# Layernorm scaling on GpSimd, v split straight from PSUM, weight preparation in pieces, and a new step order in an attention kernel

**Trace summary.** How to read it: one execution, slowest core, us unless ns; L and a number is a source line. 1 busy time by engine, 2 the same in 40 slices (tenths; PEclk the granted TensorE clock), 3 DMA queues, 4 the chain that set the end, 5 groups by cost and what they waited for, 6 DMA issues and landing times. The chain is left out here.

```text
span 924.4 us, 13709 instructions
## 1 busy us (share of the span) xinstructions
PE 824.0 (89%) x4368; PEld 652.9 (71%) x4368; DVE 716.7 (78%) x1567; ACT 464.4 (50%) x1020; POOL 364.5 (39%) x377
## 2 busy tenths in 40 slices
PE   4689999999999999999999699999999999999952
PEld 3568887888888888888888467666666666666731
DVE  5779897898989979989888446967696767776575
ACT  2346565556565565656555255544454444444421
POOL 4535643465345642564430023513342333333331
PEclk9789999999999999999999899977797778777865
DMA  6000011001110111001000520000000000000001
GB/s 186 1 1 24 24 46 46 29 19 47 46 46 6 42 46 47 28 19 47 1 1 2 188 85 1 24 23 24 24 23 23 23 23 23 23 24 23 18 29 45
DMA packets 34569, 32.42 MB, mean 35 GB/s; under 512 B 3524, under 2 KB 34244, under 8 KB 34500
## 3 DMA queue, kind: packets, MB, share of 16 engines
q1 hardware_dynamic: 34500, 31.56, 10.7%
HBM read 16.88 MB, written 14.68 MB: 34 GB/s over the span
## 5 line engine op out<-in xcount | busy, mean ns | idle before, releaser
L498 ACT ACTIVATE pT_hi<-bank 128x512 fp32r<-128x512 f32 x192 | 91.2, 492 | 100.7 <-PE bank L830 91.8
L545 ACT ACTIVATE x_all<-scores_ps,neg_max 128x384 f32<-128x384 f32 (+7 forms) x128 | 94.6, 739 | 37.2 <-DVE neg_max L675 36.8
L571 DVE TENSOR_TENSOR pT_lo<-bank,pT_hi 128x512 fp32r<-128x512 f32 x192 | 100.5, 547 | 14.9 <-ACT pT_hi L498 14.9
L675 DVE TENSOR_REDUCE neg_max<-scores_ps 128x1 f32<-128x384 f32 (+7 forms) x128 | 95.9, 751 | 20.0 <-PE scores_ps L803 19.3
L830 PE MATMUL bank<-ident,x_all 128*128 128x128 f32 x576 | 91.8, 277 | 16.5 <-DVE pT_lo L571 16.2
L376 POOL TENSOR_TENSOR rope_a<-x_all,cos_sb 128x384 f32<-128x384 f32 x60 | 61.5, 1025 | 106.6 <-ACT x_all L498 102.3
L1324 PE MATMUL cycle_ps<-h,w_sb 128*128 128x512 f32 x192 | 92.4, 617 | 12.0 <-ACT h L1090 12.0
L830 PEld LDWEIGHTS bank<-ident,x_all 128*128 128x128 f32 x576 | 66.0, 141 | 28.9 <-DVE pT_lo L571 21.7
L1039 POOL TENSOR_TENSOR h_w<-h,w_sb 128x256 f32<-128x256 f32 x48 | 36.4, 759 | 119.8 <-ACT h L1104 119.8
L722 PE MATMUL oT_ps<-pT_hi,v_hi 128*128 128x512 f32 x192 | 76.9, 400 | 1.6 <-issue 1.6
L1270 PE MATMUL made_ps<-x0T_hi,w_hi 128*128 128x512 f32 x128 | 71.0, 554 | 2.7 <-DVE x0T_lo L1136 2.7
(11 more groups left out here) (132 smaller groups left out, 2177.6 us busy)
## 6 DMA issues: line engine op xcount, KB each, us to landing
x_all<-x SPq DMA_DIRECT2D x16, 512.0 KB, 4.0
out<-x_all SPq DMA_DIRECT2D x16, 512.0 KB, 2.9
x<-x_all SPq DMA_DIRECT2D x12, 512.0 KB, 2.9
x_all<-x SPq DMA_DIRECT2D x6, 1024.0 KB, 6.3
x_all<-wqkv SPq DMA_DIRECT2D x1, 512.0 KB, 5.1
sin_sb<-sin_t SPq DMA_DIRECT2D x1, 512.0 KB, 6.9
cos_sb<-cos_t SPq DMA_DIRECT2D x1, 256.0 KB, 5.7
x_all<-wo SPq DMA_DIRECT2D x1, 256.0 KB, 5.4
```

The costliest lines, as they stand in the source:

```text
L498: return nc.scalar.activation(out, in_, ACT.Copy)
L545: nc.scalar.activation(probs[u % 2][:, k, 0:keys], scores_ps[k % 2][:, 0:keys], ACT.Exp, bias=neg_max[:, u * G + k:u * G + k + 1], accum_o ...
L571: return dve.tensor_tensor(out, whole, hi.bitcast(F32), ALU.subtract)
L675: dve.tensor_reduce(neg_max[:, u * G + k:u * G + k + 1], scores_ps[k % 2][:, 0:keys], AX_X, ALU.max, negate=True).then_inc(max_ready, 1)
```

**Starting point.**

| what | before |
| --- | --- |
| median of 3 runs | 920.91 us (916.87 to 923.62) |
| the profiled execution, span of its records | 924.4 us |
| PE busy | 824.0 us, 89% of the span |
| DVE busy | 716.7 us, 78% |
| ACT busy | 464.4 us, 50% |
| POOL busy | 364.5 us, 39% |

**Reference program.**

```python
x = x + attention(layernorm(x))      # x is (8, 1024, 256); eps 1e-5, no affine
x = x + ffn(layernorm(x))

def attention(x):                    # 2 query heads, one k and one v head of 128
    q, k = rope(x @ Wq.T), rope(x @ Wk.T)
    v = x @ Wv.T
    scores = where(causal, q @ k.T * 128 ** -0.5, -inf)
    return concat_heads(softmax(scores) @ v) @ Wo.T

def ffn(x):                          # three cycles of a small gated network
    gf = global_net(mean over tokens of x)
    out = x
    for _ in range(3):
        coupling = 0.1 + range * (0.7 * gf + 0.3 * coupling_net(out) - 0.5) * 2
        out = out + coupling * twist(out)
    return out
```

**Change tried.** GpSimd instead of VectorE normalises x, with the mean negated by VectorE first. ScalarE reads each projected tile twice from PSUM: q and k into SBUF, v rounded into `v_hi`. VectorE makes `v_lo` from PSUM, so the bank's reader is now `v_ready`. The preparation of weights is cut in six steps, placed among the steps of the first batch. All four lists have a new order, in which periods begin at another point of the batch (GpSimd's list now reaches two batches ahead).

```diff
@@ the lists (new heads of two; all four are reordered)
 "scalar": [
+    ("scores", 0, 1, 2), ("turn_x", 1, 0, 0), ("turn_p", 0, 0, 3), ("scores", 0, 1, 3),
...
+    ("scores", 0, 2, 3), ("project", 1, 0, 1), ("project", 1, 0, 2), ("prepare", 1),
...
 "gpsimd": [
-    ("project", -1, 1, 1), ("norm", 0, 0), ("project", -1, 1, 2), ("project", -1, 1, 3),
-    ("norm", 0, 1), ("project", 0, 0, 0), ("project", 0, 0, 1), ("project", 0, 0, 2),
-    ("project", 0, 0, 3), ("project", 0, 1, 0),
+    ("norm", 1, 1), ("scale", 1, 1), ("project", 1, 0, 3), ("project", 1, 1, 0),
+    ("project", 1, 1, 1), ("project", 1, 1, 2), ("project", 1, 1, 3), ("norm", 2, 0),
+    ("scale", 2, 0), ("project", 2, 0, 0), ("project", 2, 0, 1), ("project", 2, 0, 2),
@@ attention_phase
-        qkv = [room(1) for t in range(G)]
+        qk = [room(1)[:, 0:3 * HS] for t in range(G)]
...
-        wo_f = probs[1][:, 1, 0:NH * D].rearrange("p (c n) -> p c n", c=NH)
-        w1_f = probs[1][:, 2, 0:DC * D].rearrange("p (c n) -> p c n", c=DC)
+        wo_f = f.first_x0[:, 0:NH, :]
+        w1_f = f.first_x0[:, NH:NH + DC, :]
@@ GpSimd
+                    if kind == "scale":
...
+                        pool.wait_ge(rstd_ready, group + 1)
...
+                        for t in range(G):
+                            pool.tensor_scalar(xn[g][:, t, :], xt[n][:, G * g + t, :],
+                                               minus_mean[g][:, t:t + 1], rstd[g][:, t:t + 1],
+                                               ALU.add, ALU.mult).then_inc(xn_ready, 1)
...
-                        if not first:
-                            pool.wait_ge(v_hi_ready, tile + 1)
-                            split_v(pool, n, i, t)
@@ ScalarE
                         at_least(act, rot_ready, tile - G + 1)
-                        at_least(act, v_ready, tile - G + 1)
-                        copy(qkv[t][:], ps[:]).then_inc(qkv_ready, 1)
+                        copy(qk[t][:], ps[:, 0:3 * HS]).then_inc(qk_copied, 1)
+                        copy(v_hi[n][:, G * g + t, :], ps[:, 3 * HS:]).then_inc(v_hi_ready, 1)
@@ VectorE
+                    if kind == "prepare":
+                        prepare(*rest)
...
+                        dve.tensor_scalar(minus_mean[g][:], moments[g][:, :, 0], -1.0, None,
+                                          ALU.mult).then_inc(var_ready, 1)
-                    if kind == "scale":
...
-                        for t in range(G):
-                            dve.tensor_scalar(xn[g][:, t, :], xt[n][:, G * g + t, :],
-                                              moments[g][:, t, 0:1], rstd[g][:, t:t + 1],
-                                              ALU.subtract, ALU.mult).then_inc(xn_ready, 1)
...
-                        dve.wait_ge(qkv_ready, bb * TILES + i + 1)
-                        dve.tensor_copy(v_hi[n][:, i, :], qkv[t][:, 3 * HS:]).then_inc(v_hi_ready, 1)
...
+                        dve.wait_ge(v_hi_ready, bb * TILES + i + 1)
+                        low(v_lo[n][:, i, :], ps[:, 3 * HS:], v_hi[n][:, i, :]).then_inc(v_ready, 1)
@@ TensorE, reader_of
                 if kind == "project":
-                    return qkv_ready, bb * TILES + G * rest[0] + rest[1] + 1
+                    return v_ready, bb * TILES + G * rest[0] + rest[1] + 1
```

More of the change, by code:

```diff
@@ L56 @@
     "tensor": [
[L57 to L79, removed]
+        ("attend", -1, 3, 4), ("attend", -1, 3, 5), ("attend", -1, 3, 6), ("attend", -1, 3, 7),
@@ new lines @@
+        ("turn_p", 0, 0, 0), ("project", 0, 1, 3), ("turn_p", 0, 0, 1), ("turn_p", 0, 0, 2),
+        ("attend", 0, 0, 0), ("scores", 0, 1, 0), ("output", -1, 1, 0), ("output", -1, 1, 1),
+        ("scores", 0, 1, 1), ("scores", 0, 1, 2), ("turn_qk", 0, 1, 0), ("turn_qk", 0, 1, 1),
+        ("attend", 0, 0, 1), ("turn_qk", 0, 1, 2), ("scores", 0, 1, 3), ("output", -1, 1, 2),
+        ("turn_p", 0, 0, 3), ("attend", 0, 0, 2), ("output", -1, 1, 3), ("scores", 0, 2, 0),
+        ("turn_x", 1, 0, 0), ("scores", 0, 2, 1), ("scores", 0, 2, 2), ("scores", 0, 2, 3),
@@ new lines @@
+        ("turn_x", 1, 0, 1), ("turn_p", 0, 1, 0), ("attend", 0, 0, 3), ("turn_p", 0, 1, 1),
+        ("scores", 0, 3, 0), ("project", 1, 0, 0), ("project", 1, 0, 1), ("project", 1, 0, 2),
+        ("scores", 0, 3, 1), ("turn_p", 0, 1, 2), ("attend", 0, 1, 0), ("turn_p", 0, 1, 3),
+        ("turn_p", 0, 2, 0), ("turn_p", 0, 2, 1), ("attend", 0, 1, 1), ("attend", 0, 1, 2),
+        ("attend", 0, 1, 3), ("turn_p", 0, 2, 2), ("project", 1, 0, 3), ("attend", 0, 2, 0),
+        ("output", 0, 0, 0), ("output", 0, 0, 1), ("output", 0, 0, 2), ("attend", 0, 2, 1),
@@ new lines @@
+        ("attend", 0, 2, 2), ("output", 0, 0, 3), ("turn_p", 0, 2, 3), ("turn_x", 1, 1, 0),
+        ("scores", 0, 3, 2), ("turn_p", 0, 2, 4), ("turn_p", 0, 2, 5), ("scores", 0, 3, 3),
+        ("turn_p", 0, 2, 6), ("turn_x", 1, 1, 1), ("attend", 0, 2, 3), ("turn_p", 0, 2, 7),
+        ("attend", 0, 2, 4), ("attend", 0, 2, 5), ("turn_qk", 1, 0, 0), ("turn_qk", 1, 0, 1),
+        ("project", 1, 1, 0), ("turn_qk", 1, 0, 2), ("project", 1, 1, 1), ("project", 1, 1, 2),
+        ("attend", 0, 2, 6), ("turn_p", 0, 3, 0), ("turn_p", 0, 3, 1), ("scores", 1, 0, 0),
@@ L80 @@
+        ("scores", 1, 0, 1), ("attend", 0, 2, 7), ("turn_p", 0, 3, 2), ("turn_p", 0, 3, 3),
+        ("attend", 0, 3, 0), ("attend", 0, 3, 1), ("turn_p", 0, 3, 4), ("attend", 0, 3, 2),
+        ("turn_p", 0, 3, 5), ("scores", 1, 0, 2), ("turn_p", 0, 3, 6), ("attend", 0, 3, 3),
+        ("turn_p", 0, 3, 7), ("scores", 1, 0, 3),
     ],
     "scalar": [
-        ("scores", 0, 0, 1), ("project", 0, 1, 1), ("turn_p", -1, 3, 1), ("turn_p", -1, 3, 2),
-        ("turn_p", -1, 3, 3), ("turn_p", -1, 3, 4), ("turn_p", -1, 3, 5), ("scores", 0, 0, 2),
@@ L84 @@
[L84 to L95, removed]
@@ L96 @@
-        ("turn_x", 1, 1, 0), ("turn_x", 1, 1, 1), ("turn_p", 0, 3, 0), ("close", 0, 2),
-        ("scores", 1, 0, 0), ("project", 1, 1, 0),
+        ("scores", 0, 1, 2), ("turn_x", 1, 0, 0), ("turn_p", 0, 0, 3), ("scores", 0, 1, 3),
+        ("scores", 0, 2, 0), ("scores", 0, 2, 1), ("scores", 0, 2, 2), ("turn_x", 1, 0, 1),
+        ("turn_p", 0, 1, 0), ("turn_p", 0, 1, 1), ("close", 0, 0), ("project", 1, 0, 0),
+        ("scores", 0, 2, 3), ("project", 1, 0, 1), ("project", 1, 0, 2), ("prepare", 1),
@@ new lines @@
+        ("turn_p", 0, 1, 2), ("turn_p", 0, 1, 3), ("turn_p", 0, 2, 0), ("turn_p", 0, 2, 1),
+        ("close", 0, 1), ("turn_p", 0, 2, 2), ("project", 1, 0, 3), ("scores", 0, 3, 0),
+        ("scores", 0, 3, 1), ("turn_p", 0, 2, 3), ("turn_x", 1, 1, 0), ("turn_p", 0, 2, 4),
+        ("turn_p", 0, 2, 5), ("scores", 0, 3, 2), ("turn_x", 1, 1, 1), ("turn_p", 0, 2, 6),
+        ("turn_p", 0, 2, 7), ("scores", 0, 3, 3), ("turn_qk", 1, 0, 0), ("turn_qk", 1, 0, 1),
+        ("project", 1, 1, 0), ("turn_qk", 1, 0, 2), ("project", 1, 1, 1), ("project", 1, 1, 2),
@@ new lines @@
+        ("turn_p", 0, 3, 0), ("turn_p", 0, 3, 1), ("close", 0, 2), ("turn_p", 0, 3, 2),
+        ("turn_p", 0, 3, 3), ("turn_p", 0, 3, 4), ("turn_p", 0, 3, 5), ("scores", 1, 0, 0),
+        ("scores", 1, 0, 1), ("turn_p", 0, 3, 6), ("turn_p", 0, 3, 7), ("scores", 1, 0, 2),
+        ("scores", 1, 0, 3), ("close", 0, 3), ("turn_p", 1, 0, 0), ("project", 1, 1, 3),
+        ("turn_p", 1, 0, 1), ("turn_p", 1, 0, 2), ("scores", 1, 1, 0), ("turn_qk", 1, 1, 0),
+        ("turn_qk", 1, 1, 1), ("turn_qk", 1, 1, 2), ("scores", 1, 1, 1),
@@ L98 @@
     ],
     "vector": [
[L100 to L117, removed]
@@ L118 @@
-        ("turn_x", 1, 1, 0), ("turn_x", 1, 1, 1),
+        ("turn_p", 0, 0, 0), ("close", -1, 3), ("project", 0, 1, 3), ("turn_p", 0, 0, 1),
+        ("turn_p", 0, 0, 2), ("scores", 0, 1, 0), ("output", -1, 1, 0), ("scores", 0, 1, 1),
+        ("output", -1, 1, 1), ("scores", 0, 1, 2), ("turn_qk", 0, 1, 0), ("turn_qk", 0, 1, 1),
+        ("turn_qk", 0, 1, 2), ("output", -1, 1, 2), ("output", -1, 1, 3), ("scores", 0, 1, 3),
+        ("scores", 0, 2, 0), ("turn_x", 1, 0, 0), ("turn_p", 0, 0, 3), ("scores", 0, 2, 1),
@@ new lines @@
+        ("scores", 0, 2, 2), ("scores", 0, 2, 3), ("turn_x", 1, 0, 1), ("turn_p", 0, 1, 0),
+        ("scores", 0, 3, 0), ("turn_p", 0, 1, 1), ("project", 1, 0, 0), ("close", 0, 0),
+        ("norm", 1, 1), ("project", 1, 0, 1), ("project", 1, 0, 2), ("turn_p", 0, 1, 2),
+        ("turn_p", 0, 1, 3), ("scores", 0, 3, 1), ("prepare", 1, 0), ("turn_p", 0, 2, 0),
+        ("turn_p", 0, 2, 1), ("close", 0, 1), ("turn_p", 0, 2, 2), ("project", 1, 0, 3),
+        ("output", 0, 0, 0), ("output", 0, 0, 1), ("prepare", 1, 1), ("output", 0, 0, 2),
@@ new lines @@
+        ("output", 0, 0, 3), ("turn_p", 0, 2, 3), ("turn_x", 1, 1, 0), ("scores", 0, 3, 2),
+        ("turn_p", 0, 2, 4), ("turn_p", 0, 2, 5), ("prepare", 1, 2), ("scores", 0, 3, 3),
+        ("turn_p", 0, 2, 6), ("turn_x", 1, 1, 1), ("turn_p", 0, 2, 7), ("prepare", 1, 3),
+        ("prepare", 1, 4), ("prepare", 1, 5), ("turn_qk", 1, 0, 0), ("turn_qk", 1, 0, 1),
```

(131 more changed lines are left out.)

**Outcome.** Change in run time: +2.9%.

The changed kernel is slower: 952.67 us median (939.99 to 961.48) beside 922.26 us for the kernel before; the ratio is 1.029, with a 95% interval of 1.021 to 1.038. The profiled execution took 953.71 us, its span is 952.2 us. Executions that took over 1.5% longer than the fastest of their kernel count as slow: medians take them in, ratios leave them out.

What follows compares the result with a forecast made beforehand. The prediction took TensorE to bound the attention half and left the FFN half untouched: 920.9 us less 7 us of idle time before the transposes and 1 us at the start gave 913 us, range 898 to 926.

Steps and rivals of the forecast that it cites:

- TensorE is the limit, and only its 13.2 us of idle time between 60 and 468 us can be won.: Attention half, 60 to 468 us: TensorE busy for 394.82 of 408 us, so only 13.2 us to give back.
- VectorE gets faster answers, and 6 to 8 of the 10.8 us of idle time before the transposes go.: Transposes of the probabilities, attention half: VectorE's low part comes sooner, removing 6 to 8 of 10.8 us of TensorE idle time.
- VectorE's load falls by about 50 us of 408.: Attention half: VectorE sheds 40.0 us normalising and 28.2 us rounding v, gains some 17 us for v's low part.
- The start gains 1 us.: From 20 to 60 us: spreading preparation takes some 4.5 us from VectorE, GpSimd's scalings put about 2 back; gain 1 us.
- The sum, 920.9 - 7 - 1.: Whole kernel: 920.9 us less 7 in the attention half's steady stage and 1 at the start, giving 913 us.
- The strongest way to the other side: a bank of v is held longer, +13 us.: Attention half: about 0.4 us more for each of 64 tiles, delaying TensorE half the time; net 926 us; no separate chance.

**Why the prediction was wrong.**

The main cause of the measured outcome is the new order of the lists. There are two score buffers, so a score product waits until ScalarE's exponential of two steps earlier has read its buffer, and in the new order these exponentials come too late: they stand too far back in ScalarE's list, or TensorE makes three score products in a row. These waits were 39.4 us in the changed kernel's attention half and none before. With five list entries moved and nothing else, they were 7.7 us, and the kernel took 921.60 us instead of 952.67.

- *TensorE is the limit, and only its 13.2 us of idle time between 60 and 468 us can be won.* Right as a bound on the gain. It says nothing about a loss: the changed order put 34.7 us of idle time into the same stretch (408 - 373.26).
- *VectorE gets faster answers, and 6 to 8 of the 10.8 us of idle time before the transposes go.* The mechanism was right, and about the size too: all 10.8 us went, but the `attend` steps, the products with v, now wait 5.0 us for the same low part, so that TensorE's waits for it fell from 11.3 to 5.0 us. With GpSimd's normalising as the only change, the kernel took 913.54 us beside 924.59 us. That this is about what was predicted for the whole change is a coincidence: this kernel leaves v and the order as they were.
- *VectorE's load falls by about 50 us of 408.* About right: from 355.72 us between 60 and 468 us it fell to 316.24 us in the changed kernel with five list entries moved, or 311.6 us at the number of TensorE instructions of before (316.24 x 2498/2535), which is 44 us less. A low part of v from PSUM took 288 ns against the estimate of 0.3 us. A scaling on GpSimd took 559 ns against 0.75 us.
- *The start gains 1 us.* No gain is seen: by 60 us TensorE had made 153 instructions, and 161 before, in another order. It was busy for 25.27 us from 20 to 60 us, and before for 24.76 us at a lower granted clock (0.79 against 0.87), but it lost 1.2 us in the first 20 us (7.65 against 8.89).
- *The sum, 920.9 - 7 - 1.* This is the step that failed. It has no term for the new order, although all four lists were rewritten: it went on as if every wait that was zero before would stay zero. In the profile before, score products never waited for exponentials, so no row had a price for it, and the sum took the missing row for a missing cost. The runs put 39.4 us of such waits in its place. The full lists of the change showed the risk: three score steps in a row on TensorE with two buffers, and the exponential of scores (0, 1, 3) behind a `turn_x` copy whose transposes TensorE makes only after the scores (0, 2, 0).
- *The strongest way to the other side: a bank of v is held longer, +13 us.* The right worry for another kernel. With the new division of work in the step order of the kernel before, waits for v's bank took 30.8 us, and the kernel 954.87 us. In the changed kernel they are a single wait of 3.9 us at the start: the new order keeps them away, and has its waits at the score buffers instead.

What the trace doesn't settle is whether some other order of these lists gets the new division below the 913.54 us of GpSimd's normalising alone; besides the moved list entries none was tried.

**What to carry to other kernels.**

Engines that walk fixed lists wait in the order of the list, so a buffer comes free not when its reader could read it but when the reader gets that far. When a change reorders lists, go through every ring of buffers, the ones without any wait in the profile too, and look at what stands in the reader's list ahead of the read that frees each buffer, and whether that depends on something later in the writer's list. Moving work off a busy engine and reordering are two changes: GpSimd's normalising alone, in the old order, brought 11 us here, and the whole change lost 30 us. Nor would the old order have saved it: the new division of work lost 30 us there too (954.87 us).

**What the runs showed of the hardware.**

VectorE's normalising of a 128x256 tile took 829 ns on average in the kernel before, mostly beside GpSimd's rotations. It took 408 ns when the kernel before was run with the new order of steps, where VectorE waits for GpSimd's rstd first and GpSimd is idle meanwhile. The rounding of v from SBUF took 525 ns and 231 ns in the same two kernels:

```profile
L641 DVE TENSOR_SCALAR x_all<-x_all,moments,rstd 128x256 f32<-128x256 f32 x40 | 13.8, 408 | 42.8 <-POOL rstd L461 42.8
L656 DVE CAST v_hi<-x_all 128x128 fp32r<-128x128 f32 x43 | 9.5, 231 | 26.8 <-ACT x_all L503 26.4
```

These are rows of that second run, from 60 to 468 us (busy, mean ns, idle before). The kernel before alone shows the same. Its timeline has one rounding while GpSimd waits (from 218.28 to 219.19 us) and one beside GpSimd's rotation (start, duration, idle before):

```profile
218.90 0.22 DVE L651 CAST v_hi<-x_all 128x128 fp32r<-128x128 f32 x1
219.19 0.46 POOL L381 TENSOR_TENSOR v_lo<-x_all,v_hi 128x128 fp32r<-128x128 f32 x1 [0.91 <-DVE v_hi L651]
...
225.50 1.01 POOL L376 TENSOR_TENSOR rope_a<-x_all,cos_sb 128x384 f32<-128x384 f32 x1 [0.36 <-ACT x_all L498]
225.91 0.68 DVE L651 CAST v_hi<-x_all 128x128 fp32r<-128x128 f32 x1
```

So about half of what VectorE seemed to spend on the two was time beside a busy GpSimd. The Trainium skill's page "SBUF — State Buffer", section "SBUF: two separate sides", says that VectorE and GpSimd share a pair of ports, and that a VectorE operation which uses this pair (in a two-port mode, or with two inputs in SBUF beside a GpSimd operation that reads SBUF) and a GpSimd operation lock each other out of it for a whole instruction. The rows agree with that, though none of them shows the mode of an operation: the normalising and the rounding double, while the statistics of x, which read SBUF too, took 414 and 411 ns in the same two kernels, and the 128x256 output step that reads PSUM and SBUF took 483 ns in both.
